# Fan stacks read from a DRAM copy of the turned fields, and another order of the head

## The diff under test

Each batch tile's turned fields are stored to a DRAM tensor `x_cycle` (78 rows, that is, two rounds of the 39 fields), one store for each chunk, and a fan is one DMA that reads three overlapping windows of 39 rows from there. Plain stacks stay copies from SBUF to SBUF; all but one are now issued by SyncE. In the head, the first two dense blocks go ahead of the look-ups of the first batch tile, the other two behind four look-ups of the second; four transposes replace twelve products of a rounded identity; one look-up goes from ahead of the turning to behind it; one selection and the last look-up move to earlier steps.

```diff
-LOOK_LAST = (3, 1, LOOK_EARLY + 1)
+LOOK_LAST = (2, 1, LOOK_EARLY + 1)
 SELECT_EARLY = 3
-SELECT_LATE = {(1, 6): (3, 4), (3, 0): (5,), (3, 6): (6,)}
-WARM = 12
+SELECT_LATE = {(0, 6): (3,), (1, 6): (4, 5), (2, 6): (6,)}
+
+DENSE_EARLY = 2
+WARM = 4
+CYCLE = 2 * FIELDS
...
+        def cycle_rows(t, c, first):
+            start = x_cycle[t:t + 1, first:first + 1, c * COLS:c * COLS + 1]
+            wide = CHUNKS * COLS
+            return bass.AP(tensor=start.tensor, offset=start.offset, ap=[[wide, BLOCKS], [wide, FIELDS], [1, COLS]])
...
-            sp.dma_start(b1_sb[:], b1).then_inc(dense_in, 16)
+            sp.dma_start(b1_sb[:], b1).then_inc(bias_in, 16)
...
+            def store_turned(t, c):
+                if c == 0:
+                    sp.wait_ge(x_kept, kept_act(t))
+                    sp.wait_ge(x_kept_dve, kept_dve(t))
+                sp.dma_start(x_cycle[t, :, c * COLS:(c + 1) * COLS], turned_cols(t, c, slice(0, CYCLE))
+                             ).then_inc(cycled[c], 16)
...
                 def make_fan(fan):
-                    for j in range(BLOCKS):
-                        first = FANS[fan] + j
-                        sp.dma_start(fan_stack(fan, s, slice(j * FIELDS, (j + 1) * FIELDS)),
-                                     turned_cols(t, c, slice(first, first + FIELDS))
-                                     ).then_inc(stack_in[s % 2][len(PLAIN) - 1 + fan], 16)
...
+                    sp.dma_start(fan_stack(fan, s, slice(0, ROWS)), cycle_rows(t, c, FANS[fan])
+                                 ).then_inc(stack_in[s % 2][len(PLAIN) - 1 + fan], 16)
...
+                make_plain(1)
+                sp.wait_ge(cycled[c], 16 * (t + 1 if c else t))
+                make_fan(0)
+                make_plain(2)
+                make_plain(3)
+                make_fan(1)
+
+            sp.wait_ge(x_kept, kept_act(0))
+            sp.wait_ge(x_kept_dve, kept_dve(0))
+            first_plain(1)
+            store_turned(0, 1)
+            first_plain(3)
+            make_stacks(1)
+            for c in range(2, CHUNKS):
+                store_turned(0, c)
+            for c in range(2, CHUNKS):
+                make_stacks(c)
+            for t in range(1, BTILES):
+                for c in range(CHUNKS):
+                    store_turned(t, c)
+                for c in range(CHUNKS):
+                    make_stacks(CHUNKS * t + c)
...
-            act.wait_ge(ident_done, 1)
-            nc.scalar.activation(ident_r[:], ident[:], ACT.Copy).then_inc(ident_rounded, 1)
...
-            make_plains(0)
-            make_plains(1)
-            make_plains(2)
+            first_plain(PLAIN_ACT_FIRST)
...
             for i in range(NS):
                 spread(0, i)
+            for m in range(DENSE_EARLY):
+                dense_layer(m)
             for l in range(NL):
                 look_up(0, l)
-                if l >= NL - M1:
-                    dense_layer(l - (NL - M1))
             for i in range(NS):
                 spread(1, i)
             for l in range(LOOK_EARLY - 1):
                 look_up(1, l)
+            for m in range(DENSE_EARLY, M1):
+                dense_layer(m)
 
             pe.wait_ge(onehot_done, NS * LOOK_TILES)
-            pe.wait_ge(ident_rounded, 1)
+            pe.wait_ge(ident_done, 1)
             for _ in range(WARM):
-                nc.tensor.matmul(L[1][:, 0:P], ident_r[:], ident_r[:], start=True, stop=True)
-            look_up(1, LOOK_EARLY - 1)
+                nc.tensor.transpose(L[1][:, 0:P], ident[:], ident[:])
             for r in range(CHUNKS):
                 turn_x(0, r)
+            look_up(1, LOOK_EARLY - 1)
             for fan in range(len(FANS)):
                 pick_fan(fan)
```

More of the change, by code:

```diff
@@ L9 @@
 BF16 = mybir.dt.bfloat16
-F32R = mybir.dt.float32r
 I32 = mybir.dt.int32
@@ L118, with build @@
 LOOK_MORE = LOOK_EARLY
-LOOK_LAST = (3, 1, LOOK_EARLY + 1)
+LOOK_LAST = (2, 1, LOOK_EARLY + 1)
 SELECT_EARLY = 3
-SELECT_LATE = {(1, 6): (3, 4), (3, 0): (5,), (3, 6): (6,)}
-WARM = 12
-PLAIN_ACT = (1, 2, 3)
+SELECT_LATE = {(0, 6): (3,), (1, 6): (4, 5), (2, 6): (6,)}
+DENSE_EARLY = 2
+WARM = 4
 PLAIN_ACT_FIRST = 2
+CYCLE = 2 * FIELDS
+assert FANS[-1] + BLOCKS - 1 + FIELDS <= CYCLE
 def gram_at(s):
     return 3 if s == 1 else 1
-def build(nc, ids, ids_small, tables, image, dense, w0a, w0b, w1, wt1, b1, wt2, b2, wt3, out):
+def build(nc, x_cycle, ids, ids_small, tables, image, dense, w0a, w0b, w1, wt1, b1, wt2, b2, wt3, out):
     with ExitStack() as ctx:
@@ L152, in build @@
         ident = sb("ident", [P, P])
-        ident_r = sb("ident_r", [P, P], F32R)
         x_turned = sb("x_turned", [P, 2, CHUNKS * COLS])
@@ L239, in build @@
         fans_done = sem("fans_done")
-        ident_rounded = sem("ident_rounded")
+        bias_in = sem("bias_in")
         x_kept = sem("x_kept")
@@ L248, in build @@
         stack_in = [[sem(f"stack{i}_in{slot}") for i in range(MADE)] for slot in range(2)]
+        cycled = [sem(f"cycled{c}") for c in range(CHUNKS)]
         pair_formed = sem("pair_formed")
@@ L269, in build @@
         SMALL_LOADS = 4
-        DENSE_LOADS = 3
+        DENSE_LOADS = 2
         def spread_bank(t, i):
@@ L315, in fan_loads @@
         def fan_loads(s):
-            return BLOCKS * (s // 2 + (s % 2))
+            return s // 2 + (s % 2)
         def plain_loads(s):
             return s // 2 + 1
+        def cycle_rows(t, c, first):
+            start = x_cycle[t:t + 1, first:first + 1, c * COLS:c * COLS + 1]
+            wide = CHUNKS * COLS
+            return bass.AP(tensor=start.tensor, offset=start.offset, ap=[[wide, BLOCKS], [wide, FIELDS], [1, COLS]])
         def pair_at(s, n):
@@ L372, in _, with first_plain @@
             sp.dma_start(w1_t[:], w1).then_inc(w1_in, 16)
+            def store_turned(t, c):
[4 more added lines that the diff above has]
+                             ).then_inc(cycled[c], 16)
+            def first_plain(plain):
+                sp.dma_start(plain_stack(plain, 0, slice(0, ROWS)),
+                             turned_cols(0, 0, slice(PLAIN[plain], PLAIN[plain] + ROWS))
+                             ).then_inc(stack_in[0][plain - 1], 16)
             def make_stacks(s):
                 t, c = divmod(s, CHUNKS)
-                sp.wait_ge(x_kept, kept_act(t))
-                sp.wait_ge(x_kept_dve, kept_dve(t))
                 if s >= 2:
@@ L383, in make_fan, with make_plain @@
                 def make_fan(fan):
-                    for j in range(BLOCKS):
-                        first = FANS[fan] + j
-                        sp.dma_start(fan_stack(fan, s, slice(j * FIELDS, (j + 1) * FIELDS)),
-                                     turned_cols(t, c, slice(first, first + FIELDS))
-                                     ).then_inc(stack_in[s % 2][len(PLAIN) - 1 + fan], 16)
[L390 to L403, removed]
+                    sp.dma_start(fan_stack(fan, s, slice(0, ROWS)), cycle_rows(t, c, FANS[fan])
+                                 ).then_inc(stack_in[s % 2][len(PLAIN) - 1 + fan], 16)
+                def make_plain(plain):
+                    sp.dma_start(plain_stack(plain, s, slice(0, ROWS)),
+                                 turned_cols(t, c, slice(PLAIN[plain], PLAIN[plain] + ROWS))
+                                 ).then_inc(stack_in[s % 2][plain - 1], 16)
+                make_plain(1)
[19 more added lines that the diff above has]
+                    make_stacks(CHUNKS * t + c)
             sp.wait_ge(y_kept, BTILES)
@@ L444, in repeat_fields, with first_plain @@
                                      ).then_inc(x2_done, 1)
-            def make_plains(s):
+            def first_plain(plain):
                 act.wait_ge(x_kept, kept_act(0))
                 act.wait_ge(x_kept_dve, kept_dve(0))
[L450 to L456, removed]
+                act.dma_start(plain_stack(plain, 0, slice(0, ROWS)),
+                              turned_cols(0, 0, slice(PLAIN[plain], PLAIN[plain] + ROWS))
+                              ).then_inc(stack_in[0][plain - 1], 16)
             def keep_dense(m):
                 if m == 0:
-                    act.wait_ge(dense_in, 16 * DENSE_LOADS)
+                    act.wait_ge(bias_in, 16)
                 act.wait_ge(dense_done, m + 1)
@@ L576, in _ @@
                         keep_y(t - 1)
-                    if s == 1 and g == 1:
-                        make_plains(3)
                 if c == CHUNKS - 1:
@@ L1149 @@
     wt3 = dram("wt3", np.asarray(inputs["W_top3"]).reshape(TOP2 // P, P).T)
+    x_cycle = nc.dram_tensor("x_cycle", (BTILES, CYCLE, CHUNKS * COLS), F32)
     out = nc.dram_tensor("y", (1, BATCH), F32, kind="ExternalOutput").ap()
-    build(nc, ids, ids_small, tables, image, dense, w0a, w0b, w1, wt1, b1, wt2, b2, wt3, out)
+    build(nc, x_cycle, ids, ids_small, tables, image, dense, w0a, w0b, w1, wt1, b1, wt2, b2, wt3, out)
     r = _run(nc, [arrays], core_ids=[0])
```

## What the kernel has to compute

```python
e = stack([tbl_f[ids[:, f]] for f in range(39)], axis=1)      # [512, 39, 16]
h = e
for W in (W0, W1):
    h = einsum('bfd,bqd,hfq->bhd', e, h, W.reshape(128, 39, -1))
    outs.append(h)
z = concatenate(outs, axis=1).sum(axis=2)                     # [512, 256]
h = maximum(concatenate([z, dense_ctx], 1) @ W_top1 + b_top1, 0)
h = maximum(h @ W_top2 + b_top2, 0)
y = h @ W_top3
```

## Baseline

| | before |
|---|---|
| measured, median of 3 | 234.27 us |
| the profiled execution's own time, and its span | 234.74 us, 232.9 us |
| TensorE (PE) busy | 219.5 us, 94% |
| VectorE (DVE) busy | 125.0 us, 54% |
| ScalarE (ACT) busy | 48.0 us, 21% |
| GpSimd (POOL) busy | 113.8 us, 49% |
| SyncE's queue: stack DMAs | 38 of 234 KB, 90 of 78 KB |
| ScalarE's queue: stack DMAs | 10 of 234 KB |
| granted TensorE clock at 12 to 24, 24 to 36, 36 to 42, 42 to 48 us, and behind 48 us | 0.96, 0.76, 0.55, 0.88, 1.00 |
| TensorE busy in the 12 us from 24 us, the 6 us from 36 us, the 33 us from 200 us | 11.12, 4.97, 28.68 us |
| step 0 (L899) on TensorE | from 36.82 us to 47.05 us |

### Profiler output for the unedited kernel

The page is one execution under the profiler, slowest core; times in us unless marked ns, Lnnn a source line. Parts: engine busy times, 40 slices in busy tenths (PEclk is TensorE's granted clock), DMA queues, the critical chain, the costliest instruction groups (busy, mean ns, idle before and its releaser), DMA issues.

```text
span 232.9 us, 5195 instructions
## 1 busy us (share of the span) xinstructions
PE 219.5 (94%) x2142; PEld 204.3 (88%) x2142; DVE 125.0 (54%) x228; ACT 48.0 (21%) x109; POOL 113.8 (49%) x122
## 2 busy tenths in 40 slices
PE   3798988999999999999999999999999999999994
PEld 2664985989999999999999999999999998998983
DVE  6787843599762276585421666762236657721100
ACT  2022120033223401212324012123340121123002
POOL 5777777777777777777777777600000000000000
PEclk9999596799999999999999999999999999999999
DMA  6697106666111355653103565520034554300000
GB/s 192 225 351 313 10 7 194 188 175 182 42 10 8 104 158 184 182 153 89 10 7 91 159 194 179 154 87 3 0 106 138 183 163 141 102 0 3 0 3 0
DMA packets 16753, 26.14 MB, mean 112 GB/s; under 512 B 4212, under 2 KB 6697, under 8 KB 16602
## 3 DMA queue, kind: packets, MB, share of 16 engines
q1 hardware_dynamic: 11466, 20.90, 26.9%
q10 hardware_dynamic: 1616, 3.97, 5.3%
q0 software_dynamic: 3648, 0.94, 4.8%
HBM read 7.10 MB, written 0.00 MB: 31 GB/s over the span
## 4 chain that ended last, share of the span: by engine, by line
PE 68%; SPq 13%; DMA 10%; DVE 5%; issue 2%; ACT 1%; ACTq 0%; DVEq 0%
PE layer_bank L916 35%; SPq L386 9%; PE tower_bank L981 8%; DMA stacks<-x_turned 7%; PE gram_bank L836 6%; PE gram_bank L960 6%; SPq L396 4%; DMA image_sb<-image 3%; DVE pairs L690 2%; PE tower_bank L1022 2%; PE layer_bank L866 2%; DVE lookup_space L633 1%; DVE x_turned L709 1%; PE tower_bank L887 1%; PE turn_bank L887 1%
## 5 line engine op out<-in xcount | busy, mean ns | idle before, releaser
L425 POOL DMA_INDIRECT x<-tbl,idx x114 | 113.0, 991 | 35.8 <-issue 34.4
L916 PE MATMUL layer_bank<-w_t,pairs 117*128 117x128 f32 x840 | 102.2, 278 | 0.8 <-DVE pairs L690 0.2
L916 PEld LDWEIGHTS layer_bank<-w_t,pairs 117*128 117x128 f32 x840 | 96.5, 191 | 4.2 <-DVE pairs L690 2.5
L690 DVE TENSOR_TENSOR pairs<-stacks 117x512 f32<-117x512 f32 x90 | 58.1, 688 | 18.0 <-DMA stacks<-x_turned 16.3
L981 PE MATMUL tower_bank<-lookup_space,w_t 128*128 128x128 f32 x312 | 35.7, 273 | 0.0
L981 PEld LDWEIGHTS tower_bank<-lookup_space,w_t 128*128 128x128 f32 x312 | 35.1, 189 | 0.2
L701 DVE COPY lookup_space<-gram_bank 128x320 f32<-128x320 f32 x32 | 14.2, 484 | 21.8 <-PE gram_bank L960 21.7
L690 DVE TENSOR_TENSOR pairs<-x_turned,stacks 117x512 f32<-117x512 f32 x15 | 10.4, 694 | 19.9 <-DMA stacks<-x_turned 19.3
L502 ACT ACTIVATE h_rows<-layer_bank 128x512 f32<-128x512 f32 x15 | 9.0, 597 | 49.4 <-PE layer_bank L916 49.4
L513 ACT ACTIVATE lookup_space<-gram_bank 128x320 f32<-128x320 f32 x32 | 12.2, 434 | 30.4 <-PE gram_bank L960 30.4
L960 PE MATMUL gram_bank<-x_diag,h_rows 32*128 32x80 f32 x512 | 18.1, 278 | 0.0
(11 more groups left out here) (98 smaller groups left out, 148.2 us busy)
## 6 DMA issues: line engine op xcount, KB each, us to landing
stacks<-x_turned SPq DMA_DIRECT2D x38, 234.0 KB
stacks<-x_turned SPq DMA_DIRECT2D x90, 78.0 KB
w_t<-w SPq DMA_DIRECT2D x1, 2496.0 KB, 12.8
stacks<-x_turned ACTq DMA_DIRECT2D x10, 234.0 KB
x<-tbl,idx POOLq DMA_INDIRECT x114
image_sb<-image ACTq DMA_DIRECT2D x1, 880.0 KB
image_sb<-image ACTq DMA_DIRECT2D x1, 640.0 KB
wt_sb<-wt SPq DMA_DIRECT2D x1, 512.0 KB
```

Source lines behind the costliest of these rows:

```text
L425: nc.gpsimd.indirect_dma_start(out=x2[:, t % 2, f * DIM:(f + 1) * DIM], out_offset=None, in_=tables[f], in_offset=bass.IndirectOffsetOnAxi ...
L690: nc.vector.tensor_tensor(pairs[0:rows, pair_slot(s, n), :], plain_stack(plain, s, slice(0, rows)), other, ALU.mult).then_inc(pair_formed, 1)
L916: last = nc.tensor.matmul(L[s % 2][:, g * P:(g + 1) * P], pairs[0:rows, pair_slot(s, n), g * P:(g + 1) * P], w0_t[0:rows, n, :], start=(n ...
```

## A guess before measuring

TensorE, busy 94% of the span, was taken to bound the kernel. Head savings of 1.1, 0.9 and 0.9 us, less 0.6 and 0.4 us, net about 1.9 us; transfers zero. Forecast 232.2 us, range 229.8 to 234.4.

## On the chip

Change in run time: +16.1%.

The changed kernel took 271.94 us (median of four runs, 270.73 to 272.96), the kernel before 234.27 us in the same comparison: a ratio of 1.161, 95% interval 1.151 to 1.170. The prediction was 232.2 us. Some executions of a kernel run at a lower granted clock than its others and take longer; the medians and ratios here leave them out (with them the kernel before comes to 234.72 us, and the 243.46 us further down to 244.29 us).

The account below looks back on a forecast made before the run.

Parts of the forecast that it names:

- gain by less traffic ahead of them and lose by the round trip through DRAM; I count zero: Step-1 transfers, 7.33 us on the chain: less traffic ahead and the DRAM round trip were taken to cancel, net zero.
- the stacks already arrive just in time: Main steps: TensorE waits only 0.2 us for pair products, so five issues per step instead of nine buy next to nothing.
- The strongest way to slower: At the start and three batch-tile boundaries, fan reads wait 2 to 3 us for stores; half exposed gives about 237 us.
- The head, a net gain of about 1.9 us: Before 48 us, where the chain runs through TensorE: savings less what is given back come to about 1.9 us.
- The two early dense blocks: Head: two blocks of 1.05 us each go into TensorE's 1.2 us wait for the image, saving about 1.1 us.
- VectorE's chain 0.6 us: Head: VectorE's marking of rows, 2.74 us on the chain, still follows its selections, so 0.6 us is given back.
- The two late dense blocks: Head: the turning must wait until ScalarE has kept the fourth dense block, costing another 0.4 us.
- the shorter warming: Head: twelve warming products of 1.56 us become four, saving about 0.9 us.
- The look-up moved behind the turning: Head: a look-up of 1.03 us moves into the 0.88 us wait behind the turning, saving about 0.9 us.

## Afterwards

### Why the prediction was wrong

The main cause of the 37.7 us (234.27 to 271.94 us) is the shape of the new read: one transfer whose DRAM side is three windows of 39 rows sits on about three DMA engines. Cutting it into three transfers of 39 rows, with the stores, the bytes and the DRAM tensor unchanged, brought the kernel to 243.46 us, 28.5 us back. The cause was also made without DRAM: in the kernel before the change, copying 123 and 118 partitions for two of the five stacks instead of 117 took 298.4 us (one run), while copying 120 and 120 took 233.93 us. Of the rest, the stores and the wait for them make 5.3 us, the new head and the move of the plain stacks to SyncE's queue 2.8 us.

**The transfers "gain by less traffic ahead of them and lose by the round trip through DRAM; I count zero".** This is the step that failed, and with it the statement that fewer issues buy next to nothing because "the stacks already arrive just in time". The prediction counted bytes and issues and took for granted, without a reason, that one transfer of 234 KB spreads as the old ones did. The read for step 1 took 10.36 us on the chain that ended last, behind a store of 4.44 us, where the old transfer took 7.33 us. The diff shows the difference: the old fan's outer dimension is 39 partitions, the new one's is `[wide, BLOCKS]`, that is 3. In the trace the queue with only such fans on it keeps 19.1% of sixteen engines busy (3.1 engines) and moves 74 GB/s; before, with three-part fans and a plain stack, it kept 75.3% busy (12.0 engines) and moved 260 GB/s. The Trainium skill, on the page "DMA: Bandwidth & Descriptors", section "Why a DMA increments its semaphore by 16 and not by 1", states that a transfer uses the largest number of engines up to 16 that divides the slowest dimension of both sides. By it, 117, 78 and 39 rows give 13 engines, the three windows 3, 123 partitions 3, 118 two and 120 fifteen. The traces agree for the fans (3.1), and for 118 and 123 partitions (2.0 and 3.0 engines in the run that took 298.4 us); 12.0 is near 13, and for 120 partitions only the time speaks.

How slowly the stacks of a step come can be estimated from the sizes, if every fan sits on the same three engines, as the 3.1 engines with three fans under way suggest. Each of the three then carries, for a step, a third of two fans (156 KB), a thirteenth of three plain stacks (54 KB) and of a store (12 KB), 222 KB in all; when the five stacks spread over thirteen engines, each carried 90 KB. At the 74 GB/s that three engines moved, 25 GB/s each, 222 KB take about 9 us, and the trace has steps every 8.7 us. TensorE needs 7.5 us for a step (6.45 us of products and 1.06 us of the next layer). At each batch-tile boundary, where the slots are empty, VectorE waited 8.6 to 9.4 us for the first fan (2.8 to 4.8 us before). TensorE's own waits for pairs, 12.7 us in all, lie in step 1 and in the first step of each later batch tile; in the other steps it had enough work in hand, and was busy for all of the 20 us from 120 us.

**Half of the loss is the clock.** The prediction priced a late transfer by its wait alone. TensorE's standing still grew by 18.6 us, its busy time by 17.4 us with fewer instructions. After waits of 1.1 and 2.4 us between 102 and 108 us, the granted clock from 106 to 113 us was 0.56, and a pair of top-layer products took 0.43 instead of 0.22 us. With each fan read by three transfers, TensorE was busy 16.1 us less with the same instructions (220.8 against 236.9 us): behind step 0 its waits for pairs were 0.6 us at most, and the granted clock was 1.00 from 62 us on. Taken together, each microsecond of waiting cost about two.

**The strongest way to slower that it named: the fan read waits for a store to land, about 237 us.** The mechanism is real, and its size was about right: half of 2 to 3 us at the start and at three boundaries is 4 to 6 us. With the stores and the wait kept and the fans from SBUF the kernel took 242.05 us, and without them 236.73 us, so 5.3 us. VectorE's first wait at a boundary grew by 2.2 to 4.2 us. The read from DRAM itself, in three transfers, adds 1.4 us by the medians and 0.5 us by one more run of it (242.51 us). But this was not the strongest way; the shape of the read cost five times as much.

**The head, a net gain of about 1.9 us.** (Taken from 234.27 us, that sum gives 232.4 us, not the 232.2 us forecast.) It lost: with the fans back in SBUF and all the rest of the change in place the kernel took 236.73 us against 233.98 us before, a ratio of 1.012 (1.003 to 1.021), and TensorE began step 1 at 49.31 us, against 47.87 us before. TensorE's timeline of the changed kernel shows the terms (L911 is a dense block, L860 a look-up, L837 the spreading of row numbers that VectorE marks, L1084 the four transposes, L890 the turning):

```profile
7.09 2.02 PE L911 MATMUL turn_bank<-dense_t,wt_d 16*128 16x512 f32 x2
8.91 1.91 PE L911 MATMUL tower_bank<-dense_t,wt_d 16*128 16x512 f32 x2
10.75 7.33 PE L860 MATMUL gram_bank<-image_sb,lookup_space 128*128 128x128 f32 x42
...
22.15 1.26 PE L837 MATMUL layer_bank<-low,ident 21*128 21x128 bf16 x8 [3.53 <-DVE lookup_space L657]
...
31.44 0.66 PE L1084 MATMUL layer_bank<-ident 128*128 128x128 f32 x4
32.90 0.71 PE L890 MATMUL turn_bank<-ident,x 128*126 128x128 f32 x4 [0.80 <-ACT x L477]
```

- The two early dense blocks did fill the wait for the image, but they took 3.7 us there (7.1 to 10.8 us) instead of twice 1.05 us, where 1.2 us were free, and the look-ups began at 10.75 instead of 8.38 us. VectorE's selections, which follow the look-ups, then set the pace: TensorE waited 3.53 us for the marked rows, and the second tile's look-ups began at 24.5 us, 0.5 us later than before. The prediction subtracted block durations on TensorE and gave VectorE's chain 0.6 us; that chain took the whole gain.
- The two late dense blocks cost more than the 0.4 us allowed, through ScalarE's order. It keeps them (30.69 and 31.55 us) and only then copies its part of the fields, at 32.13 us, which the turning needs; before, that copy was done at 27.5 us. So the shorter warming bought nothing, and the turning began at 32.90 us instead of 32.08.
- The look-up moved behind the turning filled the gap there as forecast. Step 0 then ran at the full clock at its start (granted 1.00 against 0.55 from 36 to 42 us), but stood 2.7 us for its first plain stack (1.0 us before).
- The last look-up, moved to step 2, had no term in the prediction. VectorE makes its selection ahead of the copy that TensorE's next outer products (L984) need. With the fans in SBUF TensorE waited 2.0 us for that copy, and its next 56 products took 7.82 us, at a granted clock of 0.86 from 60 to 72 us:

```profile
62.71 1.42 PE L984 MATMUL gram_bank<-x_diag,h_rows 32*128 32x80 f32 x32 [1.99 <-DVE lookup_space L725]
64.06 7.82 PE L940 MATMUL layer_bank<-w_t,pairs 117*128 117x128 f32 x56
```

In the kernel before, the products of that step followed without a wait:

```profile
60.74 6.52 PE L916 MATMUL layer_bank<-w_t,pairs 117*128 117x128 f32 x56
```

The 2.0 us and the 1.3 us longer products are more than the whole loss of 2.8 us, but none of these terms was tried alone, so how the 2.8 us divide among them stays open.

### What to carry to other kernels

Before pricing a transfer by its bytes, look at its outermost dimension on both sides: a single transfer with an outer dimension of 3 can be far slower than three with 39 rows each, and 123 partitions slower than 120. In a profile, a queue that is alone and keeps a small, constant share of the sixteen engines busy, with low GB/s, is the sign. A stage whose buffers arrive with no slack has no room for a slower transfer, and a wait on TensorE may have to be priced with a lower clock behind it: here the waits of 2.3 to 2.5 us at the batch-tile boundaries were followed by it, waits of 0.6 us and less there were not, and a wait of 2.0 us in step 2 was in one run and not in another.

### What the runs showed of the hardware that was not expected

Two stack copies of 123 and 118 partitions made the kernel take 298.4 us, the same copies with 120 and 120 partitions 233.93 us: how the number of copied rows divides can matter more than whether data goes through DRAM, which, with each fan read in three transfers, cost 6.7 us. And about half of a 36 us longer span was TensorE's own work at the lower granted clock behind its waits.
